# First loop: the feed-forward bias as one bf16 product of nine stacked parts, in place of an f32 diagonal times the bias

### What does this kernel compute?

```python
def act_quant(x):
    scale = 127.0 / jnp.clip(jnp.max(jnp.abs(x), axis=-1, keepdims=True), 1e-05)
    q = jnp.clip(jnp.round(x * scale), -128.0, 127.0) / scale
    return x + jax.lax.stop_gradient(q - x)

def bitlinear(x, w, b):          # w: weights of -1, 0, 1 times one scale
    xq = act_quant(rmsnorm(x))
    wq = weight_quant(w)
    return jnp.einsum('bsd,fd->bsf', xq, wq) + b

h = bitlinear(x, w1, b1)         # 128 -> 512, b1 is f32 and not zero
h = jax.nn.gelu(h, approximate=False)
return bitlinear(h, w2, b2)      # 512 -> 128
```

### What was edited?

The bias is split once into three bf16 parts (high, mid, low), and 1/deq into three bf16 parts for each group. Their nine products come from a single bf16 matmul with nine live rows of contraction for each tile. The nine columns of a tile stand in a 32-column block of `ip` (128 x 4 x 32); one extra TensorE transpose turns all four blocks into one 128x128 block, which ScalarE copies with the quantised rows (640 columns, not 512). The other operand, `bit_b1_rows`, holds for each of the four tiles the bias parts in that tile's 32 rows and zeros elsewhere; VectorE makes it once, in step 1. GpSimd's `diagonal` (one 128x512 operation, last in its step) goes, and `inverse_parts` (five operations of 4 or 12 columns) comes, after `norm` and before `split_weights`. `turn_rows` now waits for it.

```diff
+    for part in range(3):
+        out[:, C_PART + part] = (ch % 32 < 9) & (ch % 32 % 3 == part)
+    for j in range(4):
+        out[:, C_TILE + j] = ch // 32 == j
...
@@ -305,9 +310,10 @@
         xc = sb("b_xc", [P, GT, D])
         xr = sb("b_xr", [P, GT, D])
         qb = [sb(f"b_q{n}", [P, GT, D], BF16) for n in range(2)]
-        qt = [sb(f"b_qt{n}", [P, GT * P], BF16) for n in range(2)]
+        qt = [sb(f"b_qt{n}", [P, GT * P + P], BF16) for n in range(2)]
         inv = sb("b_inverse", [P, GT])
-        diag = sb("b_diagonal", [P, GT, P])
+        ip = sb("b_inverse_parts", [P, GT, 32], BF16)
+        ir = sb("b_inverse_rest", [P, 2, GT])
         ge = [sb(f"b_gelu{n}", [P, GT, FF]) for n in range(2)]
         junk = sb("b_junk", [P, 2, FF])
         ssq = sb("b_ssq", [P, GT])
@@ -370,10 +376,20 @@
                 pool.tensor_tensor(mix[k][:].rearrange("p b (h e) -> p b h e", e=8), rep(wts[:], 2, 16),
                                    rep(s.headmask.rearrange("p (h e) -> p h e", e=8), 1, NSEQ), ALU.mult).then_inc(ma["mix"], 1)
 
-            def diagonal(g):
+            def inverse_parts(g):
+
+                three = s.ones[:, 0:3 * GT].rearrange("p (j a) -> p j a", j=GT)
                 pool.wait_ge(mb["inverse"], g + 1)
-                wait(pool, mb["h"], 4 * g)
-                pool.tensor_tensor(diag[:], rep(s.ident, 1, GT), rep(inv[:], 2, P), ALU.mult).then_inc(mb["diagonal"], 1)
+                wait(pool, mb["qt"], g)
+                pool.tensor_tensor(ip[:, :, 0:3], rep(inv[:], 2, 3), three, ALU.mult)
+                pool.drain()
+                pool.tensor_tensor(ir[:, 0, :], inv[:], ip[:, :, 0], ALU.subtract)
+                pool.drain()
+                pool.tensor_tensor(ip[:, :, 3:6], rep(ir[:, 0, :], 2, 3), three, ALU.mult)
+                pool.drain()
+                pool.tensor_tensor(ir[:, 1, :], ir[:, 0, :], ip[:, :, 3], ALU.subtract)
+                pool.drain()
+                pool.tensor_tensor(ip[:, :, 6:9], rep(ir[:, 1, :], 2, 3), three, ALU.mult).then_inc(mb["parts"], 1)
 
             def row_scale(g, k):
                 pool.wait_ge(mb["mv"], g + 1)
@@ -425,12 +441,13 @@
                     row_scale(a[0], a[1])
                 if a := at(i, k, 1):
                     norm(a[0], a[1])
+                if a := at(i, k, -2):
+                    inverse_parts(a[0])
                 if known(i) and 0 < 2 * i + k <= EXPERTS:
                     split_weights(i, k, 2 * i + k - 1)
                 if a := at(i, k, -3):
                     hidden_scale(a[0], a[1])
-                if a := at(i, k, -2):
-                    diagonal(a[0])
+            pool.memset(ip[:], 0.0)
             norm(0, 0)
             walk(pool, 0, LAST, 2, LO, HI, step)
 
@@ -524,6 +541,27 @@
                         dve.wait_ge(ma["top"], new[0] + 1)
                     dve.wait_ge(mb["gelu"], 4 * g + j + 1)
                     dve.tensor_reduce(am2[:, j:j + 1], ge[k][:, j, :], AX.X, ALU.max, apply_absolute_value=True).then_inc(mb["amax2"], 1)
+
+            def bias_rows():
+
+                hi, mid, lo, all_ = (q2[0][:, n, :] for n in range(4))
+                rest = ge[0][:, 0, :]
+                dve.tensor_copy(hi, s.bit_b1[:])
+                dve.drain()
+                dve.tensor_tensor(rest, s.bit_b1[:], hi, ALU.subtract)
+                dve.drain()
+                dve.tensor_copy(mid, rest)
+                dve.drain()
+                dve.tensor_tensor(lo, rest, mid, ALU.subtract)
+                dve.tensor_scalar(all_, hi, s.part_rows[:, 0:1], None, ALU.mult)
+                dve.drain()
+                dve.scalar_tensor_tensor(all_, mid, s.part_rows[:, 1:2], all_, ALU.mult, ALU.add)
+                dve.drain()
+                dve.scalar_tensor_tensor(all_, lo, s.part_rows[:, 2:3], all_, ALU.mult, ALU.add)
+                dve.drain()
+                for j in range(GT):
+                    last = dve.tensor_scalar(s.bit_b1_rows[:, j, :], all_, s.tile_rows[:, j:j + 1], None, ALU.mult)
+                last.then_inc(mb["bias_rows"], 1)
 
             def invert(g, k):
                 dve.wait_ge(mb["scale"], g + 1)
@@ -562,6 +600,8 @@
                     hidden(a[0], a[1], at(i, k, 0))
                 if a := at(i, k, 0):
                     choose(a[0])
+                if known(i) and 2 * i + k == 1:
+                    bias_rows()
                 if a := at(i, k, -4):
                     add_out(a[0], a[1])
                 if a := at(i, k, -1):
@@ -615,7 +655,7 @@
                 if b:
                     act.wait_ge(mb["qt"], b[0] + 1)
                     wait(act, mb["h"], 4 * (b[0] - 1))
-                    act.activation(qt[b[1]][:], QT[:, 0:GT * P], ACT.Copy).then_inc(mb["qt_copied"], 1)
+                    act.activation(qt[b[1]][:], QT[:, 0:GT * P + P], ACT.Copy).then_inc(mb["qt_copied"], 1)
                 if new:
                     g = new[0]
                     wait(act, ma["qk"], 2 * (g - 1))
@@ -680,7 +720,9 @@
                 if at(i, k, -1):
                     pe.wait_ge(ma["kk_copied"], 2 * at(i, k, -1)[0] + 2)
                 for j in range(GT):
-                    last = pe.transpose(QT[:, P * j:P * j + P], qb[p][:, j, :], s.ident_b[:])
+                    pe.transpose(QT[:, P * j:P * j + P], qb[p][:, j, :], s.ident_b[:])
+                pe.wait_ge(mb["parts"], g + 1)
+                last = pe.transpose(QT[:, P * GT:P * GT + P], ip[:].rearrange("p j a -> p (j a)"), s.ident_b[:])
                 last.then_inc(mb["qt"], 1)
 
             def spectrum(i, k, g):
@@ -760,9 +802,9 @@
                         pe.wait_ge(ma["spec_copied"], 4 * at(i, k, 0)[0] + 4)
                 wait(pe, mb["gelu"], 4 * g + j - 1)
                 pe.matmul(HB[j % 2][:], qt[p][:, P * j:P * j + P], s.bit_w1[:], start=True, stop=False)
-                if j == 0:
-                    pe.wait_ge(mb["diagonal"], g + 1)
-                pe.matmul(HB[j % 2][:], diag[:, j, :], s.bit_b1[:], start=False, stop=True).then_inc(mb["h"], 1)
+                if known(g) and 4 * g + j == 0:
+                    pe.wait_ge(mb["bias_rows"], 1)
+                pe.matmul(HB[j % 2][:], qt[p][:, P * GT:P * GT + P], s.bit_b1_rows[:, j, :], start=False, stop=True).then_inc(mb["h"], 1)
 
             def turn_hidden(i, k, g, p, r):
                 pe.wait_ge(mb["q2"], g + 1)
@@ -1494,6 +1536,7 @@
         s.fill = sb("slot_fill", [P, FILL, ROW // 2], I32)
         s.slots_filled = s.sem("slots_filled")
         s.ident_b = sb("ident_bf16", [P, P], BF16)
+        s.part_rows, s.tile_rows = c[:, C_PART:C_PART + 3], c[:, C_TILE:C_TILE + 4]
         s.mhalf = sb("minus_half", [P, 8])
         s.eps = sb("eps", [P, 8])
         s.one_eps = sb("one_plus_eps", [P, 8])
@@ -1502,6 +1545,7 @@
         s.bit_w1 = sb("bit_w1", [P, FF], BF16)
         s.bit_w2 = sb("bit_w2", [P, KB, D], BF16)
         s.bit_b1 = sb("bit_b1", [P, FF])
+        s.bit_b1_rows = sb("bit_b1_rows", [P, GT, FF], BF16)
         s.bit_b2 = sb("bit_b2", [P, D])
         s.bit_ws = sb("bit_w_scale", [P, 2])
         s.ln_g = sb("ln_g", [P, 2, D])
```

More of the change, by code:

```diff
@@ L31 @@
 C_TRI, C_ONE, C_DST, C_IT, C_R0, C_N0 = 1001, 1129, 1257, 1385, 1457, 1465
-C_ALL = 1473
+C_PART, C_TILE = 1473, 1476
+C_ALL = 1480
 def constants():
@@ L268, in first_layer @@
                "rows rows_copied mixed mixed_copied out x1")
-    b_names = "mv r1 amax scale q qt qt_copied h inverse diagonal gelu sq amax2 scale2 q2 q2t q2t_copied product x2 xb2"
+    b_names = "mv r1 amax scale q qt qt_copied h inverse parts bias_rows gelu sq amax2 scale2 q2 q2t q2t_copied product x2 xb2"
     ma = {n: sem("a_" + n) for n in a_names.split()}
```

### What does the profiler show before the change?

The page is one execution under the profiler, slowest core; times in us unless marked ns, Lnnn a source line. Parts: engine busy times, 40 slices in busy tenths (PEclk is TensorE's granted clock), DMA queues, the critical chain, the costliest instruction groups (busy, mean ns, idle before and its releaser), DMA issues. The chain is left out here.

```text
span 1729.6 us, 53018 instructions
## 1 busy us (share of the span) xinstructions
PE 1456.6 (84%) x17213; PEld 1229.1 (71%) x17213; DVE 1461.2 (84%) x4166; ACT 1256.2 (73%) x3770; POOL 1093.7 (63%) x1433
## 2 busy tenths in 40 slices
PE   4888888886599999999999999999999936999970
PEld 3766776763488887877787778777877735888860
DVE  3689999988599999999998999899989845888868
ACT  1477676765499988988888899888888914666640
POOL 1567665554466577777777777777777654666650
PEclk8999999998699999999999999999999967999995
DMA  4553333300000000000000000000000002332219
GB/s 135 196 197 133 131 143 136 146 1 1 13 7 7 7 11 15 19 14 11 14 17 11 12 15 15 12 11 14 16 10 8 14 27 78 83 84 79 78 35 291
DMA packets 101783, 97.20 MB, mean 56 GB/s; under 512 B 13256, under 2 KB 87275, under 8 KB 101504
## 3 DMA queue, kind: packets, MB, share of 16 engines
q1 hardware_dynamic: 79168, 70.02, 12.7%
q0 software_dynamic: 8640, 16.87, 3.0%
q10 hardware_dynamic: 13824, 8.39, 1.6%
HBM read 39.32 MB, written 56.83 MB: 56 GB/s over the span
## 5 line engine op out<-in xcount | busy, mean ns | idle before, releaser
L940 POOL TENSOR_TENSOR c_p<-c_p,c_rden 128x512 f32<-128x512 f32 x256 | 266.3, 1040 | 175.6 <-DVE c_rden L1005 173.6
L1145 ACT ACTIVATE c_p<-bank,c_nmax 128x128 f32<-128x128 f32 x1024 | 362.8, 378 | 3.6 <-DVE c_nmax L991 3.6
L1145 ACT ACTIVATION_READ_ACCUMULATOR c_p<-bank,c_nmax 128x1 f32 x1024 | 223.1, 218 | 0.0
L1316 POOL DMA_INDIRECT moe_outputs<-e_y,e_rows x142 | 152.9, 1077 | 94.0 <-DVE e_y L1345 58.2
L991 DVE TENSOR_REDUCE c_nmax<-bank 128x4 f32<-128x512 f32 x256 | 174.4, 681 | 39.9 <-PE bank L104 35.7
L102 PE MATMUL bank<-c_kvT,qk_fused 128*128 128x128 f16 x1024 | 188.6, 222 | 1.8 <-ACT c_kvT L1124 1.4
L103 PE MATMUL bank<-c_kvT,qk_fused 128*128 128x128 f16 x1024 | 188.6, 222 | 0.0
L104 PE MATMUL bank<-c_kvT,qk_fused 128*128 128x128 f16 x1024 | 188.5, 222 | 0.0
L1212 PE MATMUL bank<-const,c_p 128*128 128x128 f32 x1024 | 156.7, 276 | 12.9 <-DVE c_pT0rest L1016 12.4
L1384 ACT ACTIVATE e_h<-bank,moe_b 128x256 f32<-128x256 f32 x284 | 118.2, 466 | 65.9 <-PE bank L104 65.8
L980 POOL DMA_INDIRECT moe_slots<-r_rows,r_pos x128 | 131.0, 1023 | 35.9 <-issue 35.9
(11 more groups left out here) (296 smaller groups left out, 6096.1 us busy)
## 6 DMA issues: line engine op xcount, KB each, us to landing
moe_slots<-slot_fill SPq DMA_DIRECT2D x66, 516.0 KB, 5.2
e_rows<-moe_slots SPq DMA_DIRECT2D x71, 129.0 KB, 2.6
f_z<-moe_outputs SPq DMA_DIRECT2D x32, 256.0 KB, 4.6
x<-in_x SPq DMA_DIRECT2D x16, 256.0 KB, 3.1
a_ctx<-in_ctx SPq DMA_DIRECT2D x32, 128.0 KB, 3.2
moe_stage<-in_L_ffn_W ACTq DMA_DIRECT2D x16, 256.0 KB, 3.2
c_ctx<-in_ctx SPq DMA_DIRECT2D x128, 32.0 KB, 2.0
out_x<-x ACTq DMA_DIRECT2D x16, 256.0 KB, 5.1
```

The source lines that it names most:

```text
L940: pool.tensor_tensor(pr[r % 4][:], pr[r % 4][:], rep(rden[r % 4][:], 2, P), ALU.mult).then_inc(m["pn"], 1)
L1145: last = act.activation(pr[r % 4][:, h, :], SB[r % 2][:, P * h:P * h + P], ACT.Exp, bias=nmax[r % 4][:, h:h + 1], accum_out=den[r % 4][:, ...
L1316: pool.indirect_dma_start(s.z, bass.IndirectOffsetOnAxis(ap=xr[t % XBUF][:, h, 2 * D:ROW].bitcast(U32), axis=0), ys[t % YBUF][:, h, :], No ...
```

### How fast was the old version?

| | |
|---|---|
| time, median of 3 | 1737.15 us (1732.41 to 1739.28) |
| time of the profiled execution | 1731.45 us |
| its span | 1729.6 us |
| PE busy (matmul) | 1456.6 us, 84% |
| PEld busy (weight load) | 1229.1 us, 71% |
| DVE busy | 1461.2 us, 84% |
| ACT busy | 1256.2 us, 73% |
| POOL busy | 1093.7 us, 63% |

### What was expected?

The prediction took the first loop as bound by VectorE, busy 41.65 of 45 us in a steady stretch. Its terms, -7 -1 +4.5 +0.5 = -3 us, gave 1734 us, 8 times in 10 between 1723 and 1745.

### Did it help?

The kernel needs nearly the same time, 0.23% more.

The change made the kernel slower by a little: 1740.53 us against 1736.2 us, medians of 22 runs each, a ratio of 1.0023 (95% interval 1.0013 to 1.0032). I had forecast 1734 us, a small gain.

The account below looks back on a forecast made before the run.

Parts of the forecast that it names:

- the strongest way to a slower end: First loop: bias rows cost 6 us in full, small GpSimd operations move long ones onto VectorE's, 0.5 us a step; 1746 us.
- Bias rows on VectorE, 4.5 us: Step 1 on VectorE: eleven operations of 512 columns, about 0.43 us each, some 4.7 us, of which 4.5 us counted.
- Splitting pushed back by 0.5 us, which cancels against what the diagonal cost there: Eight weight-splitting steps: the inverse's parts delay the splitting an estimated 0.5 us, taking back the diagonal's 0.4 us there.
- 7 us from the missing diagonal in eight late steps: Late steps: a small VectorE operation takes 1.05 us beside GpSimd's diagonal, neighbours 0.2 us; 0.85 us gained in some eight steps.
- 1 us in the last steps: Last steps of the first loop, where VectorE waits briefly for gelu: the shorter TensorE bias product gains 1 us.
- TensorE's saving lies off the path while VectorE sets the pace: First loop: the cheaper bias product saves roughly 0.7 us a tile, 2.8 us a step less one transpose, off the path.

### Why was the prediction wrong?

**The main cause.** The arithmetic of the change does speed up the first loop, by 9.1 us (409.1 to 399.9 us), and the whole kernel to 0.9967 of the old time, when two pieces of its preparation stand elsewhere. As the change placed them they cost 12.5 us of loop time and turned the gain into a loss of 3.4 us (412.4 us), 1.0023 for the kernel. The two are VectorE's making of the bias rows inside step 1, and GpSimd's five small operations on the inverse scale ahead of the splitting of the expert weights. With the rows moved before the loop alone, the loop took 409.5 us; with the splitting put first alone, 409.0 us; with both, 399.9 us.

**The step that failed: the price of the new work where it stands.** The forecast of -3 us was a saving of 8 us (7 for the missing diagonal, 1 for TensorE's shorter product) less 5 us for the new work: 4.5 us for the bias rows, and 0.5 us that the sum adds without a working. The saving measured 9.1 us; the new work measured 12.5 us, not 5. Of the 12.5 us a part lies in how the engines meet afterwards: between the ninth and the sixteenth group's weighing, where the same code runs, the loop took 162.3 us with only the splitting moved and 158.7 us with both moved, and the runs do not show why. The path that the forecast called the strongest way to a slower end was the right one: the bias rows in full, and the small GpSimd operations moving the long ones, 0.5 us a step. I gave it too little weight. (Its end of 1746 us does not follow from its own terms, which use up the gain of 8 us and add 6 us to 1737 us, so 1743 us.)

**Bias rows on VectorE, 4.5 us: right where they stand, mis-sized for the loop.** The weighing behind them began 5.3 us late, and with the rows moved into VectorE's idle time before its first product only 0.6 us late. What the loop gained by that move was not 5 us, though: 2.9 us with the splitting still late (412.4 to 409.5 us), 9.1 us with the splitting first (409.0 to 399.9 us).

**Splitting pushed back by 0.5 us, which cancels against what the diagonal cost there: mis-sized.** From the second splitting on it began 0.8 to 1.7 us behind ScalarE's rounding of the weights; before the change it was 0.08 us in all but one. ScalarE waits for it before it goes on, and this wait grew from 11.6 to 17.4 us; VectorE's wait for ScalarE's next copy grew from 3.1 to 7.8 us; and VectorE lost 4.4 us between the second and the ninth group's weighing (its once-a-step reduction of the attention weights). With the splitting first, that stretch took 153.0 us instead of 159.2 us. The 1.37 us that GpSimd idled ahead of the splitting was no room for the parts: it was GpSimd's wait for the rounding, and in the changed kernel the rounding ended 1.14 us ahead of the splitting in the step shown after the change.

**7 us from the missing diagonal in eight late steps: mis-sized, from one sample.** I saw a small VectorE operation of 1.05 us that ended with the diagonal, and took it for every late step. The durations of this operation in the kernel before, 230 to 400 us (minimum, median, maximum in ns):

```profile
L468 DVE TENSOR_SCALAR a_roll<-a_roll x7: 181/182/1047, 248.1 to 387.7; 128x32 int32<-128x32 int32 x7
```

Six of seven took about 0.18 us. With the diagonal made for the first group only, the seven late steps (ninth to sixteenth weighing) gained 2.2 us in all, not 7; VectorE's busy time there fell by 2.1 us. Moving the diagonal earlier in GpSimd's order gained 2.3 us in them.

**1 us in the last steps: mis-sized.** The tail, from the last weighing to the end of the loop, gained 3.5 us. GpSimd made the diagonal last, behind its wait for ScalarE's squares, and TensorE waited 5.5 us for it. Moving the diagonal ahead of that wait, with the f32 product kept, made the tail 3.2 us shorter and the kernel 0.9968 of its time. The product alone made cheap, with the diagonal kept, made the tail 2.3 us shorter, so the two overlap and how they share the 3.5 us is not shown. I knew that the diagonal stood last in GpSimd's order, but had not looked at what this held up.

**TensorE's saving lies off the path while VectorE sets the pace: wrong too, but in the other direction.** With the product alone made cheap (the scaling of the bias left out, the diagonal and all waits kept), the loop fell from 409.1 to 398.3 us. VectorE was busy 92% of a steady stretch and hardly waited on a semaphore, but its busy time held waits: short operations that end only when the GpSimd operation beside them ends. In the cheap-product kernel the same VectorE operations took 7.0 us less busy time between the second and the last weighing. When GpSimd's long operations run is set by ScalarE, and that by TensorE: ScalarE's rounding of the weights came 2.0 us earlier in its step. An operation of 32 columns on VectorE took 0.67 us next to the splitting and 0.17 us when the splitting came earlier. The Trainium skill names such a contention (GPSIMD Engine Reference, section Specifications: GpSimd's SBUF interfaces are shared with VectorE, with contention for VectorE instructions in a 2-port mode or with two SBUF inputs). The trace agrees for that subtraction, which has two SBUF inputs (0.67 against 0.17 us); the operation of 1.05 us above has one input, and no run here shows in which mode it ran.

That the saving came to 9.1 us, near the 8 us forecast, is luck: I gave the diagonal too much and the product too little, and the two errors largely cancelled. The third error, 5 us for the new work in place of 12.5 us, did not cancel, and turned the sign: the sum was -3 us; the loop gave +3.4 us. The range, 1723 to 1745 us, held the time.

### What carries over to other kernels?

When an operation is replaced by cheaper ones, look at where the replacements stand in each engine's fixed order, and at what waits behind them: here the same arithmetic gave 1.0023 or 0.9967 by two moves. An engine that is 92% busy and hardly waits is not proof that it alone sets the pace; compare the shortest and the mean duration of its small operations, and look whether a stretched one ends with an operation of the engine that runs beside it. Before counting a collision in every step, read minimum, median and maximum over all of them. One-off set-up belongs into idle time, such as the 11 us that VectorE waits before its first product.

### What did the runs show of the hardware that was not expected?

The code behind the first loop is the same in all kernels, and yet the cross attention took from 994.3 to 1005.7 us. It was the longer, the longer the granted TensorE clock stood at its lower level (1.2 instead of 2.4 GHz) between 480 and 1390 us. From the profiled executions, lower-clock time and duration: 13.7 us and 994.3 us (before), 17.1 and 995.8 (diagonal moved), 17.1 and 996.1 (one diagonal), 17.1 and 996.6 (both moves), 23.9 and 998.8 (after), 27.3 and 1001.6 (rows moved), 27.3 and 1001.6 (splitting first), 41.0 and 1005.7 (cheap product). The windows from 600 to 800 us, kernel before:

```profile
600.00:800.00 200.00, 184.85 (x2462) 159.62 (x2460) 186.30 (x519) 178.00 (x625) 146.89 (x194) 0.99 0.05 14
```

and after:

```profile
600.00:800.00 200.00, 187.70 (x2458) 162.73 (x2454) 181.91 (x506) 174.11 (x610) 144.35 (x193) 0.97 0.05 14
```

At 0.97 VectorE gets through 506 operations where it did 519 at 0.99. In the loop itself (60 to 440 us) the lower clock lasted 44.2 us before and 85.3 us after, while TensorE was busy 313.84 and 290.98 us; the kernel with the cheap product alone had 84.6 us and still the shortest loop. The single executions of the kernel after vary the same way: 1735.3 to 1735.6 us for the three with a mean clock of 0.931 to 0.933, 1741.1 to 1745.0 us for the three at 0.925. Of the 7.0 us between the two profiled spans, 4.5 us lie in the cross attention and 3.4 us in the loop, and the rest of the program took 0.9 us less; the medians differ by 4.3 us, of which the loop explains 3.4 us. Whether the change causes more of the low clock there, or only moves the moments at which it comes, the runs do not settle.

This is also part of why the kernel with the rows moved, at 1.0042 of the kernel before, was no better than the changed kernel at 1.0023, though its loop was 2.9 us shorter. The other part, in its profiled execution, is a start of the loop 2.5 us later (37.6 instead of 35.1 us); the kernel with the diagonal moved, which changes nothing ahead of the loop, shows the same 37.6 us. What makes it so was not tried.
